# An attention block with adaptive layer norm on one core: another order of GpSimd's and VectorE's work, another layout of the q and k parts in DRAM, another start

### What does this kernel compute?

```python
# x (16, 256, 128), c (16, 128): 16 batches, 16 heads of 8
mod = (silu(c) @ wmod).reshape(16, 6, 1, 128)
sa, ca, ga, sb, cb, gb = (mod[:, i] for i in range(6))
ga = (2 * (ga >= 0) - 1) * maximum(abs(ga), 0.25)      # gb likewise
h = layernorm(x) * (1 + ca) + sa
qkv = h @ W_qkv + b_qkv                                # split into q, k, v
energy = einsum('bqhe,bkhe->bqhk', q, k)
attn = softmax(energy, axis=-1) / sqrt(128)
x = x + ga * (einsum('bihv,bvhd->bihd', attn, v).reshape(B, N, E) @ W_out + b_out)
h = layernorm(x) * (1 + cb) + sb
x = x + gb * (dequantised(_mx_quantize(h)) @ dequantised(_mx_quantize(weight)).T + bias)
```

### What does the change do?

- GpSimd: the first normalisation (`normalise1`) of the next batch stands before the low part of q, and the second split of the maxima before the second reciprocal deviation; `modulate2` follows `centre2` directly.
- VectorE: the first statistics are taken at substeps 13 and 14, one step earlier than before, where they were at 7 and 8. Before the steps the weights' quantisation stands ahead of the modulation rows, whose arithmetic has fewer instructions, and the constants are finished before the steps.
- The columns of the q and k weights are put in another order by a copy on ScalarE, so that a partition of q or k is (row, pair) and not (pair, row). A store of parts is two transfers, one for the high and one for the low part, each with 16 rows of 8 x 256 values outermost; before, it was one, with 8 pairs outermost.
- The first k is stored and laid out by ScalarE's queue; batch 1's parts are stored and laid out before the last load of x and the store of the modulation rows; the first v is projected before the steps.

Left out of the diff are the two DRAM tensors' other uses, the arithmetic of the modulation rows, and buffers and semaphores.

```diff
@@ -62,7 +62,8 @@
 
 def adaln_block(nc, x, w_qkv, b_qkv, w_out, b_out, w_ffn, b_ffn, cond, w_mod, out):
     mod_rows_dram = nc.dram_tensor("mod_rows_dram", [NB, 4 * E], F32, kind="Internal").ap()
-    parts_dram = nc.dram_tensor("parts_dram", [NB, 2, 2, D, 2, HALF, T], F32, kind="Internal").ap()
+    q_dram = nc.dram_tensor("q_dram", [NB, 2, D, 2, HALF, T], F32, kind="Internal").ap()
+    k_dram = nc.dram_tensor("k_dram", [NB, 2, D, 2, HALF, T], F32, kind="Internal").ap()
 
     with ExitStack() as ctx:
         def sb(name, shape, dt=F32):
...
@@ -316,6 +317,28 @@
                                         rstd1[:, c % 2, n:n + 1], ALU.add, ALU.mult)
             ins.then_inc(xhat_ready, 1)
 
+        def store_part(eng, c, kind):
+            for u in range(2):
+                eng.dma_start((q_dram, k_dram)[kind][c, :, :, u].rearrange("r d i t -> (r d) i t"),
+                              qk_parts[:, c % 2, kind, u, :].bitcast(F32)).then_inc(parts_stored[kind], 16)
+
+        def lay_out(eng, c, kind):
+
+            wait(eng, (parts_stored[kind], 32 * (c + 1)), (p2_full, 16 * (c - RING + 1)))
+            if c < RING:
+                eng.wait_ge(rows_filled[c], 2)
+            for r in range(2):
+                part = (q_dram, k_dram)[kind][c, r].rearrange("d u i t -> d u (i t)")
+                if kind == 0:
+                    dst = q_rows[64 * r:64 * r + QUAD, c % RING, :, :].rearrange("a i t -> a (i t)")
+                    eng.dma_start(dst.bitcast(F32), part.unsqueeze(2).to_broadcast([D, 2, 2, HALF * T])
+                                  ).then_inc(laid_out[c % RING], 16)
+                else:
+                    for u in range(2):
+                        dst = k_rows[64 * r + u:64 * r + QUAD:2, c % RING, :, :].rearrange("a i t -> a (i t)")
+                        eng.dma_start(dst.bitcast(F32), part[:, u:u + 1, :].to_broadcast([D, 2, HALF * T])
+                                      ).then_inc(laid_out[c % RING], 16)
+
         block = ctx.enter_context(nc.Block())
 
 
@@ -327,7 +350,9 @@
             sp.dma_start(wmod_sb[:, :], w_mod).then_inc(wmod_loaded, 16)
             sp.dma_start(wqkv_sb[:, :], w_qkv).then_inc(wqkv_loaded, 16)
             for n in range(3):
-                sp.dma_start(bqkv_col[:, n:n + 1], b_qkv[n * E:(n + 1) * E].rearrange("(p a) -> p a", a=1)
+                bias = b_qkv[n * E:(n + 1) * E]
+                sp.dma_start(bqkv_col[:, n:n + 1], bias.rearrange("(i x a) -> x i a", i=HALF, a=1) if n < 2 else
+                             bias.rearrange("(p a) -> p a", a=1), allow_slow_non_contiguous=True
                              ).then_inc(wqkv_loaded, 16)
             for dst, src in ((wout_raw[:, :], w_out), (wf_sb[:, :], w_ffn)):
                 sp.dma_start(dst, src).then_inc(weights_loaded, 16)
@@ -336,32 +361,6 @@
                              ).then_inc(weights_loaded, 16)
             sp.dma_start(x_all[:, 2:4, :, :], x_tok[:, 2:4]).then_inc(x_in[2], 16)
 
-            def store_part(c, kind):
-
-                if c < FIRST:
-                    sp.wait_ge(first_low, 2 * c + kind + 1)
-                else:
-                    sp.wait_ge(low_ready, 2 * (c - FIRST) + kind + 1)
-                sp.dma_start(parts_dram[c, kind].rearrange("r d u i t -> i (r d) u t"),
-                             qk_parts[:, c % 2, kind, :, :].bitcast(F32)).then_inc(parts_stored[kind], 16)
...
             def place_max(b, half):
 
                 wait(sp, (maxT_saved, 2 * b + half + 1))
@@ -381,17 +380,18 @@
                 sp.dma_start(out_tok[:, b:b + 1].rearrange("p a t e -> p (a t) e"), out_sb[:, :, :]
                              ).then_inc(out_stored, 16)
 
-            store_part(0, 0)
-            store_part(0, 1)
-            lay_out(0, 0)
-            lay_out(0, 1)
+            sp.wait_ge(first_low, 1)
+            store_part(sp, 0, 0)
+            lay_out(sp, 0, 0)
+            sp.wait_ge(first_low, 3)
+            store_part(sp, 1, 0)
+            sp.wait_ge(first_low, 4)
+            store_part(sp, 1, 1)
+            lay_out(sp, 1, 0)
+            lay_out(sp, 1, 1)
             sp.dma_start(x_all[:, 4:NB, :, :], x_tok[:, 4:NB]).then_inc(x_in[3], 16)
             sp.wait_ge(rows_ready, 1)
             sp.dma_start(mod_rows_dram, mod_rows[:, :, :].rearrange("b a n -> b (a n)")).then_inc(rows_stored, 16)
-            store_part(1, 0)
-            store_part(1, 1)
-            lay_out(1, 0)
-            lay_out(1, 1)
             for b in range(-1, NB + 2):
                 c = b + 3
                 if b == -1:
@@ -404,10 +404,12 @@
                 if has(b - 2):
                     store(b - 2)
                 if in_steps(c):
-                    store_part(c, 0)
-                    store_part(c, 1)
-                    lay_out(c, 0)
-                    lay_out(c, 1)
+                    sp.wait_ge(low_ready, 2 * (c - FIRST) + 1)
+                    store_part(sp, c, 0)
+                    sp.wait_ge(low_ready, 2 * (c - FIRST) + 2)
+                    store_part(sp, c, 1)
+                    lay_out(sp, c, 0)
+                    lay_out(sp, c, 1)
                 if has(b + 1):
                     place_max(b + 1, 1)
             sp.wait_ge(out_stored, 16 * NB)
@@ -496,6 +498,8 @@
                     residual2(b - 2)
                 if has(b + 1):
                     split_max(b + 1, 0)
+                if in_steps(c + 1):
+                    normalise1(c + 1)
                 if in_steps(c):
                     low_part(c, 0, q_saved)
                 if has(b):
@@ -504,16 +508,13 @@
                     ffn_weights(b - 1)
                 if in_steps(c):
                     low_part(c, 1, k_saved)
+                if has(b + 1):
+                    split_max(b + 1, 1)
                 if has(b - 1):
                     invert_deviation(b - 1)
                     if b != NB:
                         centre2(pool, b - 1)
-                if has(b + 1):
-                    split_max(b + 1, 1)
-                if has(b - 1) and b != NB:
-                    modulate2(pool, b - 1)
-                if in_steps(c + 1):
-                    normalise1(c + 1)
+                        modulate2(pool, b - 1)
 
 
         @block.scalar
@@ -528,8 +529,11 @@
             act.wait_ge(ident_ready, 1)
             fill(q_rows, 0, 0.0, 0.0)
             fill(k_rows, 0, 0.0, 1.0)
+            act.wait_ge(wqkv_loaded, 16 * 4)
+            act.activation(wqk_sb[:, :, :].rearrange("p k (x i) -> p k x i", i=HALF),
+                           wqkv_sb[:, 0:2 * E].rearrange("p (k i x) -> p k x i", k=2, i=HALF), ACT.Copy
+                           ).then_inc(wqk_ready, 1)
             act.wait_ge(modT_ready, 1)
-            act.wait_ge(wqkv_loaded, 16 * 4)
 
             def save_hT(c):
 
...
@@ -576,10 +580,14 @@
             save_hT(0)
             first_qk(0, 0, q_full)
             first_qk(0, 1, k_full)
+            save_hT(1)
+            act.wait_ge(first_low, 2)
+            store_part(act, 0, 1)
+            first_qk(1, 0, q_full)
+            lay_out(act, 0, 1)
+            first_qk(1, 1, k_full)
             fill(q_rows, 1, 0.0, 0.0)
-            save_hT(1)
-            first_qk(1, 0, q_full)
-            first_qk(1, 1, k_full)
+            save_v(0)
             fill(q_rows, 2, 0.0, 0.0)
             fill(q_rows, 3, 0.0, 0.0)
             for b in STEPS:
@@ -601,7 +609,7 @@
                         save(b - 1, onT_full, y_full, onT[:, :], ps_post[:, :], onT_saved)
                     if s == 9 and in_steps(c):
                         save_qk(c, 1, k_full, k_saved)
-                    if s == 13 and has(b + 1):
+                    if s == 13 and has(b + 1) and b >= 0:
                         save_v(b + 1)
                     if s == 15 and has(b + 1):
                         save_maxT(b + 1, 1)
@@ -655,38 +663,19 @@
             aggregate1(0)
             dve.wait_ge(cT_full, 1)
             dve.tensor_copy(cT[:, :], ps_pre[:, 0:NB]).then_inc(cT_ready, 1)
-            stats1(1)
-            aggregate1(1)
             dve.wait_ge(rstd1_ready, 1)
             scale_x(dve, 0)
             dve.wait_ge(mod_full, 1)
             dve.tensor_copy(shiftT[:, :], ps_post[:, 0:NB])
             dve.tensor_scalar(scaleT[:, :], ps_post[:, NB:2 * NB], 1.0, None, ALU.add).then_inc(modT_ready, 1)
+            stats1(1)
+            aggregate1(1)
             dve.wait_ge(rstd1_ready, 2)
             scale_x(dve, 1)
 
             first_low_part(0, 0)
             first_low_part(0, 1)
 
-            dve.wait_ge(rows_full, 1)
-            rows_psum = ps_o[0:NB, :].rearrange("b (a n) -> b a n", a=4)
...
-            first_low_part(1, 0)
-            first_low_part(1, 1)
             dve.wait_ge(weights_loaded, 16 * 4)
             dve.wait_ge(wqkv_loaded, 16 * 4)
             wblk = lambda t: t[:, :].rearrange("p (k n) -> p k n", n=BLK)
@@ -706,6 +695,27 @@
             dve.wait_ge(dve_setup, n)
```

(81 more changed lines are left out.)

### What did one profiled run look like?

One profiled execution on the slowest core, in us unless ns is written; L12 is line 12 of the kernel. 1 busy time (PEld: TensorE's weight loads), 2 busy tenths in 40 slices (PEclk: granted clock), 3 DMA queues, 4 the chain that ended last, 5 costly groups with the idle time before them and its releaser, 6 DMA issues.

```text
span 309.7 us, 7403 instructions
## 1 busy us (share of the span) xinstructions
PE 261.8 (85%) x2538; PEld 170.6 (55%) x2538; DVE 234.8 (76%) x599; ACT 214.3 (69%) x435; POOL 175.8 (57%) x351
## 2 busy tenths in 40 slices
PE   2708999998989898989899898989898999999832
PEld 1206675665656565656565656556565655566421
DVE  5556767797979888888888888889888888852343
ACT  6640247887878787878787878777878776777500
POOL 3720133358485857676766767676767672736530
PEclk9955557999999999999999999999999999999965
DMA  5377653545353525353535253534445351100000
GB/s 136 93 198 233 179 156 97 161 109 166 81 163 89 164 89 164 94 157 102 146 113 146 100 154 107 149 112 134 129 110 151 90 156 35 39 19 22 0 17 18
DMA packets 20277, 35.45 MB, mean 114 GB/s; under 512 B 2544, under 2 KB 16000, under 8 KB 18192
## 3 DMA queue, kind: packets, MB, share of 16 engines
q1 hardware_dynamic: 20096, 34.85, 39.7%
q10 hardware_dynamic: 144, 0.13, 0.1%
HBM read 23.93 MB, written 10.52 MB: 111 GB/s over the span
## 4 chain that ended last, share of the span: by engine, by line
PE 36%; POOL 27%; DVE 12%; DMA 10%; issue 8%; SPq 3%; ACT 2%; POOLq 0%; ACTq 0%
PE ps_p L822 12%; DMA parts_dram<-qk_parts 6%; PE ps_o L852 6%; PE ps_pre L874 5%; POOL xh L290 4%; POOL rstd L455 3%; POOL h L300 3%; DVE neg_max L716 3%; POOL xm L296 3%; POOL xhat L315 3%; POOL hd L310 3%; POOL hq L307 3%; PE ps_post L919 2%; POOL rstd L439 2%; SPq L362 2%
## 5 line engine op out<-in xcount | busy, mean ns | idle before, releaser
L716 DVE TENSOR_REDUCE neg_max<-ps_p 128x2 f32<-128x512 f32 x256 | 165.9, 683 | 41.3 <-PE ps_p L822 40.7
L570 ACT ACTIVATE probs<-ps_p 128x512 f32<-128x512 f32 x256 | 140.4, 596 | 19.6 <-PE ps_p L837 16.0
L822 PE MATMUL ps_p<-k_rows,q_rows 62*128 62x256 f32 x512 | 104.7, 324 | 13.5 <-DMA k_rows<-parts_dram 10.2
L837 PE MATMUL ps_p<-q_rows,k_rows 64*128 64x256 f32 x512 | 101.2, 313 | 0.8 <-ACT probs L570 0.5
L822 PEld LDWEIGHTS ps_p<-k_rows,q_rows 62*128 62x128 f32 x512 | 74.8, 199 | 44.5 <-DVE neg_max L716 23.3
L837 PEld LDWEIGHTS ps_p<-q_rows,k_rows 64*128 64x128 f32 x512 | 71.1, 189 | 3.9 <-ACT probs L570 2.5
L852 PE MATMUL ps_o<-probs,v_aug 128*32 128x256 f32 x1024 | 68.8, 387 | 0.0
L450 POOL TENSOR_TENSOR qk_parts<-qk_full_sb,qk_parts 128x256 fp32r<-128x256 f32 x28 | 20.5, 733 | 42.5 <-ACT qk_parts L551 42.5
L852 PEld LDWEIGHTS ps_o<-probs,v_aug 128*32 128x32 f32 x1024 | 27.0, 110 | 19.7 <-issue 0.5
L455 POOL TENSOR_TENSOR rstd<-ve,minus_half 128x2 f32<-128x2 f32 x16 | 11.2, 700 | 39.2 <-DVE ve L633 39.2
L562 ACT ACTIVATE maxT<-ps_pre 16x256 fp32r<-16x256 f32 x32 | 11.7, 365 | 14.0 <-PE ps_pre L881 14.0
(11 more groups left out here) (102 smaller groups left out, 365.4 us busy)
## 6 DMA issues: line engine op xcount, KB each, us to landing
parts_dram<-qk_parts SPq DMA_DIRECT2D x32, 256.0 KB
q_rows<-parts_dram SPq DMA_DIRECT2D x32, 256.0 KB
k_rows<-parts_dram SPq DMA_DIRECT2D x64, 128.0 KB
modb<-mod_rows_dram SPq DMA_DIRECT2D x16, 256.0 KB, 3.5
out_dram<-out_sb SPq DMA_DIRECT2D x16, 128.0 KB, 1.9
x_all<-in_L_attn_x_dram SPq DMA_DIRECT2D x1, 1536.0 KB, 8.9
q_rows<-maxT SPq DMA_DIRECT2D x64, 8.0 KB
probs<-in_L_wmod_dram SPq DMA_DIRECT2D x1, 384.0 KB, 3.1
```

Source lines behind the costliest of these rows:

```text
L570: act.activation(probs[:, v % 2, u % 4, :], ps_p2[:, (16 * b + u) % P2_BANKS, :], ACT.Exp).then_inc(exp_done, 1)
L716: dve.tensor_reduce(neg_max[:, half, :, r, j], ps_p1[:, (16 * b + s) % P1_BANKS, :].rearrange("p (q k) -> p q k", q=QT), AX_X, ALU.max, ne ...
L822: ins = pe.matmul(ps_p1[:, (16 * b + s) % P1_BANKS, t * T:(t + 1) * T], q_rows[64 * r:64 * r + ROWS1, slot, i, t * P:(t + 1) * P], k_rows[ ...
L837: ins = pe.matmul(ps_p2[:, (16 * b + u) % P2_BANKS, t * T:(t + 1) * T], k_rows[64 * r:64 * r + ROWS2, slot, i, t * P:(t + 1) * P], q_rows[ ...
```

### How long did it take before?

| | |
|---|---|
| median of 3 runs | 311.42 us (311.26 to 312.79) |
| the profiled execution | 311.46 us, its span 309.7 us |
| TensorE matmuls (PE) busy | 261.8 us, 85% of the span |
| VectorE (DVE) busy | 234.8 us, 76% |
| ScalarE (ACT) busy | 214.3 us, 69% |
| GpSimd (POOL) busy | 175.8 us, 57% |
| granted TensorE clock, mean | 0.923 of full speed |

### Faster or slower?

Faster: a run takes 3.3% less time than it did.

The changed kernel took 300.81 us (median of 4, 300.35 to 307.58), the kernel before 311.58 us in the same comparison: a ratio of 0.967, interval 0.960 to 0.974. A fifth execution, which is not in the median, took 303.82 us. The profiled execution is the one of 307.58 us (span 305.8 us, against 298.6 us of the two quickest); its 15 steps take as long as in two later profiles with the same order of work (221.6 against 221.8 and 221.7 us), so its steps can be read, and what it has more is put down to its start, which is read with care.

The account below looks back on a forecast made before the run. The prediction took a loop closing once per step (15.98 us) through GpSimd, TensorE and VectorE to bound the steady steps. 311.4 - 12.7 (steps) - 4 (start) = 294.7 us; predicted 295, range 287 to 304 with 8 chances in 10.

Parts of the forecast that it names:

- The main mechanism: GpSimd in the steady steps: second split of the maxima (0.46 us) and a later batch's first normalisation (1.64 us) leave the loop.
- I take 0.85 us per step, for 15 steps 12.7 us: Steady steps: gain from GpSimd's two moved items, of 2.1 us not all coming back; TensorE's floor allows 1.3 us per step.
- I count 4 us: Start: stores over 16 rows, a second queue for the first k and earlier batch 1 stores shorten the serial chain.
- the forecast's limit: Start: once the store chain is shorter, batch 0's own scores limit, as VectorE must still reduce 16 heads.
- The way to a slower kernel: First statistics delay block scales by GpSimd's whole gain; ScalarE's k transfers start batch 0 later: 316 us, slower 0.05.

### Why was the prediction right, and where it was short?

The forecast was 295 us from 311.4, in a range of 287 to 304, by a shorter loop in the steps (12.7 us) and a shorter start (4 us). 300.8 us came out: a gain of 10.8 us where 16.4 was forecast. The main mechanism was right, both terms were too large, and the range was wide enough for it.

- **The main cause is GpSimd's order.** The forecast said that the second split of the maxima and a later batch's first normalisation stood in the loop that sets the step, and did not belong there. With this order alone, on the kernel before, the step fell from 15.98 to 15.06 us and the time from 311.7 to 301.5 us. With VectorE's part alone the time stayed (312.1 us, ratio 1.000 with an interval of 0.997 to 1.003). The start and the stores are not needed for it: both loops reordered on the old start took 303.9 us. All the other parts of the change together add nothing that the times can tell apart: the whole change took 300.8 us, and the intervals of the two ratios (0.965 to 0.975 for GpSimd's order alone, 0.960 to 0.974 for the whole) overlap. What the new start gains, the new place of the first statistics takes back: on the old start, moving them as well cost 2.4 us (303.9 against 301.5 us).

- **The step that failed: "I take 0.85 us per step, for 15 steps 12.7 us".** The 15 steps got 9.2 us shorter, 0.61 us each. The forecast had named the cost, the first statistics in VectorE's stretch ahead of the block scales, and still priced the sum at about what GpSimd's order brings by itself (0.92 us in a steady step). Measured, the place at substeps 13 and 14 puts 0.34 us back into a steady step (15.40 instead of 15.06 us); GpSimd then waits up to 1.3 us for the scales. With the statistics put back to substeps 7 and 8 in the changed kernel, the 15 steps took 218.2 us instead of 221.6. That is 12.6 us less than before, nearly the 12.7 of the forecast: what the term lacked is the 3.4 us that the statistics cost. An addition to an engine with 2.26 us idle per step is not free: what counts is whether it stands between the second statistics, which close the loop, and the block maxima, which quantisation waits for.

- **The other term that was too large: "I count 4 us" for the start.** Between 1.6 and 3.1 us came, and the runs do not say it closer: 1.6 is what the 9.2 us of the steps leave of the medians' 10.8, and 3.1 is the difference between both loops reordered on the old start (303.9 us) and the whole change (300.8). The serial store of 8.53 us did go, and batch 0's scores did start sooner when nothing was in the way (21.7 us instead of 24.4). The forecast put this down to the stores over 16 rows, the second queue and the new place ahead of the modulation rows together. The place alone may be much of it: before, a store of the same form for batch 0, with no 1,536 KB load of x ahead of it, took 4.98 us, and the 32 KB of modulation rows now behind that load take 8.32. No run separates the three.

  The forecast held that batch 0's scores, with VectorE's 16 maxima, would be the next limit. Two other waits came first. First, GpSimd's fills of v's pads and the k rows kept VectorE from scaling batch 1: in the profiled execution that took 6.28 us, with the fills held back 0.60 us. ScalarE now stores the first k only after it has saved batch 1's normalised input, which waits for this scaling: it issued the store at 15.63 us, and at 11.54 with both waits taken away. Second, SyncE waits for the stored modulation rows ahead of placing the first maxima. Before, two stores and their layouts were issued between the store of these rows (20.18 us) and their load (34.15 us) and covered it. Now nothing stands between them, and with the fills held back the queue stood still from 27.7 to 35.55 us. With both taken away (the fills held back, and SyncE's wait moved behind the placing of the maxima) batch 0's second rstd came at 66.0 us, against 69.4 before: 3.4 us of the 4 were there. That kernel took 299.1 us. Its chain from 21.9 us on does run over batch 0's scores and VectorE's maxima, so the forecast's limit is the one that comes next.

- **The way to a slower kernel did not come about.** It had the statistics give back all that GpSimd gains, and the k transfers on ScalarE's queue start batch 0 later. The statistics gave back 0.34 of 0.92 us in a steady step. With both waits of the start taken away ScalarE issued the first k store at 11.54 us and its layouts from 14.64 us, and batch 0's scores began at 21.9 us. In the profiled execution of the changed kernel they began at 26.5 us, 2.1 us later than before, but by the delayed scaling.

- **The stores over 16 rows** are off the chain of the steady step in both kernels, so the forecast gave them nothing there, and 222.2 us for the 15 steps with the old stores against 221.6 with the new ones agrees. They were not timed alone at the start. The Trainium skill, "DMA: Bandwidth & Descriptors", section "Why a DMA increments its semaphore by 16 and not by 1", says that a transfer is spread over the largest number of engines up to 16 that divides the slowest dimension of both its sides. By that rule, as an estimate, the change goes from 8 engines to 16. The first k store, now two of 128 KB, was done 3.19 us after the issue of the first (15.63 to 18.82 us) and 2.52 us after that of the second; as one of 256 KB it took 4.98 us. The direction agrees, but both were beside other transfers, and no run here counts engines.

Open stays why executions of one kernel differ by up to 7 us. Both waits of the start show in late executions (307.58 us, and 303.72 us with the second alone), and with both taken away four executions agree within 1.7 us; that these two are all of it is not shown.

### What carries over to other kernels?

Find the loop that closes once per step, and ask of each item on it, engine by engine, whether the loop needs it there: moving 2 us of GpSimd's work into its own idle time gave 0.92 us per steady step, with no work removed. Then ask the same of what moves in return: the first statistics, on an engine with time to spare, cost 0.34 us per steady step where they landed inside the loop. When a start is shortened by taking out what stood in between, look for the wait that was hidden behind it.

### What did the runs show of the hardware?

GpSimd's fills kept VectorE out of a two-part scaling not for the length of one instruction but for five in a row, 8.45 to 14.68 us: it took 8.54 to 14.83 us, and 0.60 us once the fills waited for it. In the kernel before the same scaling also started 0.09 us after the first fill, but took 1.04 us and was done at 8.58 us, long before the fills at 13.81; why it got in there and not here is not settled. The Trainium skill, "SBUF — State Buffer", section "Who interferes with whom", says that the two engines share a pair of ports, that VectorE uses it in its two-port modes, which `tensor_scalar`, the instruction of this scaling, can enter where its operands allow it, and that the first to issue then holds the pair for its whole instruction while the other is fully blocked. The blocking agrees, though no run here shows VectorE's mode; that it outlasts several instructions of the other engine is what the trace adds.

With the old start TensorE's clock made no difference that shows. Windows of GpSimd's order alone and then of both loops reordered, the same start (window, length, busy us of PE, PEld, DVE, ACT, POOL, clock, DMA share, GB/s):

```profile
20.00:44.00 24.00, 19.10 (x71) 14.28 (x72) 16.02 (x38) 4.64 (x11) 5.37 (x12) 1.00 0.67 200
```

```profile
20.00:44.00 24.00, 18.29 (x63) 13.30 (x65) 14.26 (x34) 3.37 (x8) 5.36 (x12) 0.50 0.66 195
```

The one was granted 2.4 GHz (1.00), the other 1.2 GHz (0.50), and batch 0's second rstd came at 70.2 and 70.1 us. This does not carry over to a start in which TensorE has less to wait for. The same window of the changed kernel with both waits of the start taken away:

```profile
20.00:44.00 24.00, 21.16 (x80) 14.59 (x82) 18.04 (x40) 11.33 (x19) 7.25 (x17) 0.51 0.67 195
```

TensorE is busy for 21.16 of 24 us here, almost all of it at 1.2 GHz, and between 26 and 35 us the chain of waits runs over its matmuls. What 2.4 GHz would give there was not measured.
